# The bias of the memory stages as a ones product, the scores copied by ScalarE

## The diff under test

The bias row is split once, in ffn_b, into a rounded part and the rest; `brow_r` holds the rounded part in partition 0, the rest in partition 32, and zeros elsewhere. A matrix of ones times `brow_r`, one more product of 384 columns for each tile, adds the bias in PSUM. ScalarE then copies both tiles to `rg`, after the first tanh of the gate and before `xb`, in the pair in which the products are made; VectorE's add, which came at the start of the next pair, is gone.

```diff
+        brow_r = sb("brow_r", [P, 384], F32R, where=tctx)
...
-                        mm = product_pe(pe, MEM_A[r][:, s, 0:384], s, w1_hi, w1_lo, 0, 384, XT_HI[r], XT_LO[r])
+                        product_pe(pe, MEM_A[r][:, s, 0:384], s, w1_hi, w1_lo, 0, 384, XT_HI[r], XT_LO[r], stop=False)
+                        mm = pe.matmul(MEM_A[r][:, s, 0:384], ones[:, :].bitcast(F32R), brow_r[:, :],
+                                       start=False, stop=True)
...
         def mem_act(act, phase):
+            def read(q, r):
+
+                act.wait_ge(sem("used"), past(phase, "used") + q + 1)
+                if not fixed_below(q, 2):
+                    act.wait_ge(sem("pr"), past(phase, "pr") + q - 1)
+                    act.wait_ge(sem("gelu"), past(phase, "gelu") + q - 1)
+                act.activation(rg[:, r, :, :], MEM_A[r][:, :, 0:384], ACT.Copy).then_inc(sem("read"), 1)
...
                     act.activation(th1[:, 1 - r, :], lrn[:, 1 - r, :], ACT.Tanh, scale=0.5).then_inc(sem("t1"), 1)
-
+                if exists(q, NP):
+                    read(q, r)
+                if exists(q - 1, NP):
                     for s in (0, 1):
                         t = 2 * (q - 1) + s
...
             def route(q, r):
-                dve.wait_ge(sem("used"), past(phase, "used") + q + 1)
-                if not fixed_below(q, 2):
-                    dve.wait_ge(sem("pr"), past(phase, "pr") + q - 1)
-                    dve.wait_ge(sem("gelu"), past(phase, "gelu") + q - 1)
-                dve.tensor_tensor(rg[:, r, :, :], MEM_A[r][:, :, 0:384], brow[:, :].unsqueeze(1).to_broadcast([P, 2, 384]),
-                                  ALU.add).then_inc(sem("read"), 1)
                 dve.wait_ge(sem("read"), past(phase, "read") + q + 1)
...
+        def bias_dve(dve, chain):
+
+            dve.wait_ge(sem("mem_loaded"), MEM_LOADED)
+            chain(dve.tensor_copy(brow_r[:, :], brow[:, :]))
+            chain(dve.tensor_tensor(brow[:, :], brow[:, :], brow_r[:, :].bitcast(F32), ALU.subtract))
+            chain(dve.tensor_scalar(brow[:, :], brow[:, :], ident[:, 32:33], None, ALU.mult))
+            chain(dve.scalar_tensor_tensor(brow_r[:, :], brow_r[:, :].bitcast(F32), ident[:, 0:1], brow[:, :],
+                                           ALU.mult, ALU.add))
+
+        def ffn_b_dve(dve, chain, q):
+            if q == 1:
+                bias_dve(dve, chain)
+            if q == NP - 2:
+                weight_top_dve(dve, chain)
...
-            ffn_dve(dve, chain, "ffn_b", lambda q: weight_top_dve(dve, chain) if q == NP - 2 else None)
+            ffn_dve(dve, chain, "ffn_b", lambda q: ffn_b_dve(dve, chain, q))
```

## The program it belongs to

```python
def _L1_ffn_ref(hidden_states, ...):
    query = hidden_states @ Wq.T
    rq = query @ Wr.T
    rk = aux_keys @ Wr.T
    router_scores = einsum('bsr,nr->bsn', rq, rk) / sqrt(RDIM) + log_rel
    top_scores, top_idx = top_k(router_scores, K)                 # K = 8 of 128 slots
    attn = einsum('bsd,bskd->bsk', query, aux_keys[top_idx]) / sqrt(BOT) + log_rel[top_idx]
    w = softmax(attn)
    aux_out = einsum('bsk,bskh->bsh', w, aux_values[top_idx]) @ Wvd.T @ Wvu.T
    learned = gelu(hidden_states @ Wu1.T + bu1) @ Wu2.T + bu2     # 128 hidden units
    u = clip(0.5 * norm_var + 2.5 * sigmoid(learned), 0, 5)
    gate = sigmoid(gate_w1 * clip((u - 0.5) / 1.5, 0, 1) + gate_bias)
    gate = where(gate < 0.05, 0, gate)
    return hidden_states + gate * aux_out

x = x + 0.5 * _L0_ffn_ref(layernorm(x))
x = x + _L0_attn_ref(layernorm(x))
x = x + 0.5 * _L0_ffn_ref(layernorm(x))
x = x + 0.5 * _L1_ffn_ref(layernorm(x))      # memory stage mem_a
x = x + _L1_attn_ref(layernorm(x))
x = x + 0.5 * _L1_ffn_ref(layernorm(x))      # memory stage mem_b
```

## Baseline

| | before |
|---|---|
| time, median of 3 runs | 3451.79 us (3447.96 to 3451.99) |
| profiled execution: time | 3452.02 us |
| profiled execution: span | 3450.2 us |
| TensorE matmul busy | 3193.3 us (93%) |
| VectorE busy | 2409.5 us (70%) |
| ScalarE busy | 1628.3 us (47%) |
| GpSimd busy | 1056.1 us (31%) |
| 2440 to 2480 us, in mem_a: TensorE, VectorE busy | 27.88, 30.34 of 40 us |
| the same: ScalarE, GpSimd busy | 21.35, 19.80 of 40 us |

### One profiled run, no edit

One profiled execution on the slowest core, in us unless ns is written; L12 is line 12 of the kernel. 1 busy time (PEld: TensorE's weight loads), 2 busy tenths in 40 slices (PEclk: granted clock), 3 DMA queues, 4 the chain that ended last, 5 costly groups with the idle time before them and its releaser, 6 DMA issues.

```text
span 3450.2 us, 79051 instructions
## 1 busy us (share of the span) xinstructions
PE 3193.3 (93%) x25774; PEld 2412.5 (70%) x25774; DVE 2409.5 (70%) x4370; ACT 1628.3 (47%) x3083; POOL 1056.1 (31%) x1145
## 2 busy tenths in 40 slices
PE   6899999999999999999999999988787889888976
PEld 5688888888888888888888888866573222222224
DVE  5766666666666666666666666666778888888856
ACT  3443333333433333333343343342533888888874
POOL 3443323423433433332342343342441000000004
PEclk9999999999999999999999999979987999999999
DMA  2100000000000000000000000020001111111001
GB/s 108 48 16 19 21 26 20 17 30 20 17 30 20 17 30 17 20 19 28 20 17 30 20 17 30 17 86 1 1 5 23 24 24 23 23 24 24 21 1 49
DMA packets 42670, 86.38 MB, mean 25 GB/s; under 512 B 12480, under 2 KB 17280, under 8 KB 38112
## 3 DMA queue, kind: packets, MB, share of 16 engines
q1 hardware_dynamic: 42016, 83.32, 7.8%
q10 hardware_dynamic: 576, 2.10, 0.2%
HBM read 60.99 MB, written 8.39 MB: 20 GB/s over the span
## 4 chain that ended last, share of the span: by engine, by line
PE 80%; DVE 8%; issue 4%; ACT 3%; SPq 2%; POOL 1%; DMA 1%; DVEq 0%; ACTq 0%; POOLq 0%
PE psum L724 19%; PE psum L699 17%; PE psum L804 10%; PE psum L433 6%; DVE m L1991 4%; PE psum L1906 4%; PE psum L790 3%; PE psum L831 3%; PE psum L1926 3%; PE psum L785 3%; PE psum L833 3%; PE psum L766 2%; PE psum L1861 2%; SPq L2087 1%; ACT pp L1953 1%
## 5 line engine op out<-in xcount | busy, mean ns | idle before, releaser
L1991 DVE TENSOR_REDUCE m<-psum 128x1 f32<-128x1024 f32 x512 | 595.3, 1215 | 73.4 <-PE psum L1861 67.9
L963 ACT ACTIVATE kvt<-psum,w_down 128x512 f32<-128x512 f32 x256 | 176.0, 687 | 931.8 <-PE psum L724 931.7
L1953 ACT ACTIVATE pp<-psum 128x512 f32<-128x512 f32 x1024 | 556.3, 596 | 75.2 <-PE psum L1926 52.3
L1147 DVE TENSOR_TENSOR x<-psum,x 128x512 f32<-128x512 f32 x512 | 341.9, 688 | 89.5 <-PE psum L804 65.0
L1906 PE MATMUL psum<-pp,vst 128*32 128x256 f32 (+1 forms) x3840 | 325.9, 412 | 15.5 <-ACT xb L1961 14.0
L1227 POOL TENSOR_SCALAR w_raw<-w_raw,w_up 128x512 f32<-128x512 f32 x132 | 225.5, 1725 | 332.9 <-DVE w_up L1029 332.9
L724 PE MATMUL psum<-w_lo,xa_hi 128*128 128x256 f16 x2048 | 311.8, 275 | 0.0
L724 PE MATMUL psum<-w_hi,xa_hi 128*128 128x256 f16 x2048 | 307.9, 273 | 0.0
L724 PE MATMUL psum<-w_hi,xa_lo 128*128 128x256 f16 x2048 | 307.7, 273 | 0.0
L1276 POOL TENSOR_TENSOR sq<-sq,at 128x512 f32<-128x512 f32 x128 | 171.4, 1339 | 436.0 <-ACT at L998 427.6
L724 PEld LDWEIGHTS psum<-w_lo,xa_hi 128*128 128x128 f16 x2048 | 181.1, 98 | 88.3 <-issue 70.6
(11 more groups left out here) (289 smaller groups left out, 7259.5 us busy)
## 6 DMA issues: line engine op xcount, KB each, us to landing
w_raw<-in_w_heads SPq DMA_DIRECT2D x33, 1024.0 KB, 4.8
ow_raw<-in_ow_heads SPq DMA_DIRECT2D x32, 256.0 KB, 2.6
qst<-qkt_hi SPq DMA_DIRECT2D x256, 32.0 KB, 1.9
x<-in_x SPq DMA_DIRECT2D x4, 1024.0 KB, 14.2
dt_tab<-in_decay SPq DMA_DIRECT2D x32, 128.0 KB, 2.0
x_kept<-x SPq DMA_DIRECT2D x4, 1024.0 KB, 4.3
x_in<-x_kept SPq DMA_DIRECT2D x4, 1024.0 KB, 9.0
qst<-qkt_lo SPq DMA_DIRECT2D x128, 32.0 KB, 2.0
```

The source lines that it names most:

```text
L963: act.activation(kvt[:, r, 2 * half:2 * half + 2, :, :], PKV[half].rearrange("p (c a n) -> p c a n", c=2, a=2), ACT.Silu, scale=w_down[:, ...
L1147: dve.tensor_tensor(x[:, tt, :], OUTP[c % 2][:, :], x[:, tt, :], ALU.add)\
L1953: act.activation(pp[:, 4 * (st % 2) + i, :], ST[(4 * st + i) % 3][:, :], ACT.Exp, scale=1.0 / float(np.sqrt(HD))).then_inc(sem("probs"), 1)
L1991: dve.tensor_reduce(m1[:, col:col + 1], SB[slot_of(d, i)].rearrange("p h n -> p (h n)"), AX, ALU.max).then_inc(sem("max_read"), 1)
```

## Forecast, written ahead of the run

Middle memory-stage pairs were taken as bound by a 10.8 us loop through x, normalizations and tanh, which the change leaves alone. 3451.8 - 4.1 (stage ends) + 2.0 (stage starts) gave about 3449.9; forecast 3450.0 us, 3446.0 to 3454.0.

## On the chip

The kernel needs nearly the same time, 0.19% more.

The changed kernel is slower: 3457.28 us against 3450.57 us, medians of 20 runs each, ratio 1.0019 (95% interval 1.0013 to 1.0025). The runs after spread from 3447.26 to 3463.25 us, those before from 3446.28 to 3455.57.

What follows compares the result with a forecast made beforehand.

Steps and rivals of the forecast that it cites:

- 3451.8 - 4.1 + 2.0: Time before, less gains at both memory stages' ends (3.4 and 0.7 us), plus about 1 us at each stage's start.
- The change acts in the two memory stages alone: Only the two memory stages, about 90 us each of 3450 us, were expected to change.
- The middle pairs gain nothing: Memory stages' middle pairs: the change shortens only VectorE's bias add and GpSimd's cubic, not the 10.8 us pacing loop; gain nothing.
- The last pairs gain 3.4 us in the first memory stage: Last three pairs, first memory stage: tanh waits for the cubic alone, so an earlier cubic saves 3.4 us, up to 1.5 each.
- the start costs 1 us: At a memory stage's start, TensorE and ScalarE set the pace, so added products and copy cost about 1 us a stage.
- The second memory stage about even: Second memory stage: 0.7 us gained at its end, against about 1 us lost at its start.
- The other side named: Memory stages: ScalarE's copy, waiting for products, delays xb 0.8 us in each of 16 pairs, giving 3462 us; slower had chance 0.06.

## Review

### Why the prediction was wrong

The prediction was 3450.0 us (3446.0 to 3454.0), within 0.2%; measured were 3457.28 us against 3450.57. Its sum is off by 0.2 us (3451.8 - 4.1 + 2.0 is 3449.7), and it started from the median of three runs, 1.2 us above that of twenty; neither matters beside what follows.

- **"The change acts in the two memory stages alone" is the step that failed.** The rest of the program was put at nothing. In work that is right; in the program it is not. Main cause of the outcome: the instructions that the change adds to TensorE in the first memory stage move the code of the attention loop behind it by 24 instructions, and at two of the five jumps back to that loop's top, in the profiled execution, TensorE stood still while the loop was fetched again. Attention took 840.2 instead of 828.8 us, with two stops of 4.3 and 4.5 us that no engine and no data transfer ended, and 58 instead of 40 packets on TensorE's instruction queue in the whole program. With 24 idle instructions (semaphore increments that nobody waits for) in TensorE's program and the work as before, the kernel took 3461.72 against 3449.96 us and had two such stops; with 128 it stopped at all five jumps and took 3475.70.
- **Not the data, not the work.** With the whole change, but the loop moved on by 232 idle instructions more (256 in all, one packet), the stops were gone; the kernel took 3455.11 us, because the idle instructions themselves held up two stages by about 7.7 us. With the change in the second memory stage alone, which stands behind the attention loop, the kernel took 3450.22 us and had no stop.
- **The middle pairs gain nothing, because tanh there waits for ScalarE's normalizations as long as for the cubic: right.** The cubic now ended 2.2 us before tanh, and tanh still waited for the two normalizations; the pair went from 10.77 to 10.70 us.
- **The last pairs gain 3.4 us in the first memory stage, and the start costs 1 us: right in kind, too small in sum.** The stage went from 103.3 to 98.7 us, 4.6 less, not 2.4; in the three other profiles of kernels without the change in this stage it took 103.3 to 103.5. From the stage's start the first store of x came 0.4 us later (30.4 to 30.8 us) and the last tanh 4.7 us earlier (88.4 to 83.7).
- **The second memory stage about even (0.7 us gained at its end, 1 us lost at its start): slightly better.** Between the kernels before and after it went from 95.8 to 96.5 us, but at clocks of 0.90 and 0.87. At 0.90 it takes 94.2 to 94.3 us with the change and 94.9 to 95.8 without, at 0.87 96.5 with and 98.3 without.
- **The other side named, that ScalarE's copy of the scores holds up xb in every pair, did not come about:** the copy took 0.81 us in 2.2 us of idle time, and 1.03 us of it were left.

So the memory stages came out better than forecast, and the loss, 11.4 us in the profiled execution, stood in a stage that the prediction did not look at.

The Trainium skill, "Runtime: NRT & Kernel Launch", section "Instruction fetch mechanics", says that an engine's program is refilled in 16 KiB blocks of 256 instructions. The traces agree on the blocks (0.66 MB in 40 packets, 16.5 KB each). The same section of the Trainium skill says that TensorE's instruction memory holds 2048 instructions. The Trainium skill says there, too, that a taken branch whose target is not in the current window of two pages stalls until that page is fetched. The traces agree that such a stall exists (2.9 us a jump on average with 128 idle instructions, 4.3 to 4.5 us with the loop 24 further on). The attention loop is 1708 instructions in the built program, if each float32 value product counts as two loads and two multiplies (the profile shows it so). That is an estimated 6.7 blocks of the size that the Trainium skill gives: by its figure of 2048 the loop would be kept at every place, by its window of two pages it would be fetched again at every jump. Here it was kept at its old place and one packet further on, and not 24 or 128 instructions further on. The measurement decides.

Why the place counts stays open. One account is that the loop then reaches into one block more, and that the fetching ahead drives out its first block. No run shows it: in blocks of 256 instructions, counted from the first instruction of the built program, the loop lies in seven blocks both at its old place and 24 instructions further on, and in eight only 128 further on, so the account needs some 34 to 57 instructions of start-up code ahead of it. Nor is it shown why, at 24 instructions, only two of five jumps had to fetch, and not the same two in the two profiles (the third and the fifth with the change, the second and the fifth with the idle instructions).

### What to carry to other kernels

A change also moves all code behind it on each engine whose program it lengthens. Here that cost 11.4 us in a stage that the diff does not touch, more than the change gained. Before a small gain or loss is put down to the changed lines, cut both traces into stages, and look at those that the diff does not touch: the packets of the instruction queue, and an engine's stops marked "issue" at the top of a long loop. Idle instructions put into the unchanged kernel, as many as the change adds, tell the two apart with one run: here 24 of them took it from 3449.96 to 3461.72 us.

### What the runs showed that was not expected

- This TensorE loop of 1708 instructions was fetched once and kept, or fetched again when it jumped back to its top, depending on its place by as little as 24 instructions. A jump that fetches cost 5 to 7 us, against the 828.8 us of attention before (5.1 on average with five, 5.7 and 7.3 with two), more than its stop of 2.9 to 4.5 us. Without stops attention took 826.4 to 828.8 us, so these prices are good to about 1 us.
- After a stop of 4.3 us the granted clock fell to 0.59 over the next 6 us, and was back at 1.00 in the 7 us after.
- A semaphore increment on TensorE that nobody waits for took about 0.16 us: with 80 of them at the entry of attention it stood for 13.3 us, with 77 at that of the first memory stage for 12.9.
